# Channel attention as a stream of heads: float32 scores in 32-row tiles instead of bfloat16 parts stacked in DRAM

## The diff under test

q and k stay on the chip in float32, four heads in one operand, each in its own group of 32 partitions (3 slots for mask, bias and maximum, and 2 times 8 rows of channels, of which a per-partition factor keeps one head's for k). The projection matmuls write this layout from padded weights, and a second matmul of one-row operands adds the bias row. The score matmuls are float32 and use a 32-row tile of TensorE. The 32 heads of both rows form one stream: scores by query of heads t and t+1, then scores by key of heads t-14 and t-13. Scores by query have two banks as before, scores by key four single-head banks, of which one exponential takes two. The maxima are turned by matmuls against the identity into the slot's rows, and DVE adds them to q. x is loaded once for each row, straight into the place where the residual is added. The stacks, their DRAM scratch and the bfloat16 splits are gone. GpSimd clears the padded operands, and ACT copies q, k and v out of PSUM. TensorE begins with three 512-column matmuls on constants. The two condition products move into the stream. The loads for the feed-forward block and the GRU no longer wait for the attention; the 6 MB load to `big`, where the attention's operands now lie, waits for its last product with the values.

```diff
+GROUPS = 4
+HEADS0 = B * H
+RING0 = 2
+RING0_S = 4
+LAG0 = 14
+WARM = 3
...
-    stacks = m.ring[:].rearrange("p (s n) -> p s n", s=2)
-    q_st = stacks[:, 0, 0:4096].bitcast(BF16).rearrange("p (u h t) -> p u h t", u=2, h=H)
-    k_st = stacks[:, 1, 0:4096].bitcast(BF16).rearrange("p (u h t) -> p u h t", u=2, h=H)
...
+            load_x(sp, a, m, 0)
             sp.dma_start(mask[:, 0], a["cond_2048"][0:1].broadcast_to([P, D])).then_inc(mask_loaded[0], 16)
+            sp.dma_start(rows[32:33].rearrange("p u t -> p (u t)"), a["cond_2048"].rearrange("b d -> (b d)").unsqueeze(0)).then_inc(b_loaded, 16)
+            sp.dma_start(b0[32:33, :], a["L0_cond_b"].unsqueeze(0)).then_inc(b_loaded, 16)
+            sp.wait_ge(m.dma_x[0], 16)
+            sp.wait_ge(mask_loaded[0], 16)
+            sp.wait_ge(w_loaded, 32)
+            load_x(sp, a, m, 1)
             sp.dma_start(mask[:, 1], a["cond_2048"][1:2].broadcast_to([P, D])).then_inc(mask_loaded[1], 16)
             cond_load(sp, a, m)
             sp.dma_start(m.w_qkv1[:], a["L1_cond_W_qkv"].rearrange("(k p) n -> p k n", p=P)).then_inc(m.dma_w[0], 16)
             load_l1(sp, a, m)
+            load_gru(sp, a, m)
+            load_ffn(sp, a, m)
+            sp.wait_ge(pv_s, 4 * B)
             load_l2(sp, a, m)
             gru_sync(sp, out, gru)
...
+            def project(b, s, q_bank, k_bank, k_at):
+                if b == 0 and s == 0:
+                    pe.wait_ge(padded, 1)
+                    pe.wait_ge(m.dma_x[0], 16)
+                nc.tensor.matmul(bank(q_bank, 0, D), wq[:, s], row(m.X, b), start=True, stop=True).then_inc(qk_proj, 1)
+                if s == 0:
+                    pe.wait_ge(xk_s, b + 1)
+                    pe.wait_ge(rows_s, b + 1)
+                    if b == 0:
+                        pe.wait_ge(spread_s, 1)
+                nc.tensor.matmul(bank(k_bank, k_at, k_at + D), wk[:, s], xk[:, b], start=True, stop=False)
+                nc.tensor.matmul(bank(k_bank, k_at, k_at + D), spread_rows[0:33], rows[0:33, b], start=False, stop=True).then_inc(qk_proj, 1)
+            def values(b, at):
+                if b == 0:
                     pe.wait_ge(wv_loaded, 16)
                 for k in range(2):
+                    mm = nc.tensor.matmul(bank(at, k * P, (k + 1) * P), row(m.X, b)[:, k * P:(k + 1) * P], w3[:, 2], start=True, stop=True)
                 mm.then_inc(v_proj, 1)
...
+            def scores_by_query(n):
+                b, s, v, j = where(n)
+                if j == 0:
+                    if v == 0:
+                        pe.wait_ge(q1_s, SETS * b + s + 1)
+                    if b == 0 and s == 0:
+                        pe.wait_ge(k_first, v + 1)
+                    else:
+                        pe.wait_ge(k_later, PAIR * (SETS * b + s - 1) + v + 1)
+                if n >= RING0:
+                    pe.wait_ge(nmax_s, n - RING0 + 1)
                 for q in range(2):
+                    mm = nc.tensor.matmul(bank(A_BANKS[n % RING0], q * D, (q + 1) * D), q1[group(j), b, s, q * P:(q + 1) * P],
+                                          kk[group(j), b, s, v], start=True, stop=True, tile_position=(32 * j, 0))
+                mm.then_inc(by_query[j], 1)
...
+            def warm_up():
+                pe.wait_ge(warm_s, 1)
+                for _ in range(WARM):
+                    nc.tensor.matmul(bank(J_BANK), yraw[:, 0:P], yraw, start=True, stop=True)
+            def turn_max(f):
+                at = TURN_BANK(f)
+                pe.wait_ge(nmax_s, 8 * (f + 1))
+                for q in range(2):
+                    for j in range(GROUPS):
+                        mm = nc.tensor.matmul(m.ps[group(j), at, q * P:(q + 1) * P], nmax[:, f, j, q], m.ident,
+                                              start=True, stop=True, tile_position=(0, 32 * j))
                 mm.then_inc(mturned, 1)
+            def scores_by_key(n):
+                b, s, v, j = where(n)
+                if v == 0 and j == 0:
+                    pe.wait_ge(q2_s, SETS * b + s + 1)
+                if n >= RING0_S and n % PAIR == 0:
+                    pe.wait_ge(exp_s, (n - RING0_S) // PAIR + 1)
+                for k in range(2):
+                    mm = nc.tensor.matmul(bank(S_BANKS[n % RING0_S], k * D, (k + 1) * D), kk[group(j), b, s, v, k * P:(k + 1) * P],
+                                          q2[group(j), b, s], start=True, stop=True, tile_position=(32 * j, 0))
+                mm.then_inc(by_key[j], 1)
+            def channel_pv(g):
+                b, a_, r = g // 4, g % 4 // 2, g % 2
+                if g % 4 == 0:
+                    pe.wait_ge(v_evac, b + 1)
+                    if b > 0:
+                        pe.wait_ge(yraw_s, b)
+                pe.wait_ge(exp_s, 2 * g + 2)
+                for k in range(2):
+                    for j in range(4):
+                        mm = nc.tensor.matmul(m.ps[group(j), Y_BANK, a_ * D:(a_ + 1) * D], vz[:, b, k, 4 * (g % 4) + j],
+                                              prob[:, (4 * g + j) % 8, k], start=(r == 0 and k == 0), stop=(r == 1 and k == 1),
+                                              tile_position=(0, 32 * j))
+                mm.then_inc(pv_s, 1)
...
+            warm_up()
+            project(0, 0, S_BANKS[0], S_BANKS[1], 0)
+            project(0, 1, S_BANKS[2], S_BANKS[2], D)
+            for t in range(0, HEADS0 + LAG0, 2):
+                for n in (t, t + 1):
+                    if n < HEADS0:
+                        scores_by_query(n)
+                for n in (t - LAG0, t - LAG0 + 1):
+                    if n >= 0:
+                        scores_by_key(n)
+                if t == 2:
+                    values(0, Y_BANK)
+                if t == 6:
+                    cond_products(nc, pe, m, J_BANK, 0)
+                if t == 10:
+                    pe.wait_ge(m.cond_step, 1)
+                    turn_max(0)
+                if t == 12:
+                    pe.wait_ge(q2_s, 1)
+                    project(1, 0, J_BANK, J_BANK, D)
+                if t == 14:
+                    pe.wait_ge(k_later, 4)
+                    values(1, J_BANK)
+                if t == 16:
+                    pe.wait_ge(v_evac, 2)
+                    project(1, 1, J_BANK, J_BANK, D)
+                if t == 18:
+                    pe.wait_ge(k_later, 6)
+                    turn_max(1)
+                if t == 22:
+                    pe.wait_ge(q2_s, 2)
+                    cond_products(nc, pe, m, J_BANK, 1)
+                if t == 26:
+                    pe.wait_ge(m.cond_step, 5)
+                    turn_max(2)
+                if t == 32:
+                    select(0)
+                if t == 34:
+                    turn_max(3)
+                if t == 42:
+                    turn_x(0)
+                if t >= LAG0 + 4 and (t - LAG0) % 4 == 0:
+                    channel_pv((t - LAG0) // 4 - 1)
+            channel_pv(2 * 4 - 1)
             pe.wait_ge(m.dma_w[0], 32)
+            proj_qk(0)
             select(B - 1)
             proj_v(0)
...
+            def copy_q1(b, s, at):
+                act.wait_ge(qk_proj, 2 * (SETS * b + s) + (1 if b == s == 0 else 2))
+                if b == 0 and s == 0:
+                    act.wait_ge(variant_s, 1)
+                nc.scalar.activation(q1[:, b, s], bank(at, 0, D), ACT.Identity, bias=bias_slot).then_inc(q1_s, 1)
+            def copy_k(b, s, at):
+                for v in range(PAIR):
+                    nc.scalar.activation(kk[:, b, s, v], bank(at, D, 2 * D), ACT.Copy, scale=variant[:, v:v + 1]).then_inc(k_later, 1)
+            def copy_values(b, at):
+                act.wait_ge(v_proj, b + 1)
+                if b == 0:
+                    act.wait_ge(blocks_s, 1)
+                dst = vz[:, b].rearrange("p k (g r j) c -> p (k g) r j c", r=2, j=4)
+                src = bank(at, 0, D).rearrange("p (a r j d) -> p a r j d", a=4, r=2, j=4)
+                for r in range(2):
+                    ins = nc.scalar.activation(dst[:, :, r, :, 16 * r:16 * r + 8], src[:, :, r], ACT.Copy)
+                ins.then_inc(v_evac, 1)
+            def channel_exps(n):
+                for i in (n, n + 1):
+                    act.wait_ge(by_key[i % GROUPS], i // GROUPS + 1)
+                if n >= 8:
+                    act.wait_ge(pv_s, n // 4 - 1)
+                at = S_BANKS[n % RING0_S]
+                nc.scalar.activation(prob[:, n % 8:n % 8 + 2].rearrange("p n k t -> p n (k t)"), m.ps[:, at:at + 2], ACT.Exp).then_inc(exp_s, 1)
...
+            for g, n in enumerate(("WqT", "WkT")):
+                act.dma_start(w3[:, g], a[n]).then_inc(w_loaded, 16)
+            act.dma_start(w3[:, 2], a["WvT"]).then_inc(wv_loaded, 16)
             act.wait_ge(ident_s, 1)
             preload(ACT.Exp)
+            copy_q1(0, 0, S_BANKS[0])
+            copy_q1(0, 1, S_BANKS[2])
+            copy_k(0, 1, S_BANKS[2])
+            copy_values(0, Y_BANK)
+            for t in range(12, HEADS0 + LAG0, 2):
```

(177 more changed lines are left out.)

320 lines of the change are left out of this document (29 added, 291 removed).

## What the kernel has to compute

```python
def _L0_cond_ref(x, mask, Wq, Wk, Wv, b):          # x: [B, 128, 256]
    def proj(W):
        y = jnp.einsum('oc,bct->bto', W, x)
        return y.reshape(B, T, H, Dh).transpose(0, 2, 1, 3)   # H = 16, Dh = 8, T = 256
    Q, K, V = (proj(Wq), proj(Wk), proj(Wv))
    att = jnp.einsum('bhqd,bhkd->bhqk', Q, K) * (1.0 / math.sqrt(Dh))
    att = att + b[0]
    m = mask[:, None, None, :]
    att = att * m + (1.0 - m) * NEG_INF
    att = jax.nn.softmax(att, axis=-1)
    y = jnp.einsum('bhqk,bhkd->bhqd', att, V)
    ...

x = x + _L0_cond_ref(x, cond_2048, ...)   # channel attention, changed here
x = x + _L1_cond_ref(x, ...)              # token attention, 16 heads
x = x + _L2_cond_ref(x, ...)              # 16 heads of 128, then a feed-forward block
x = x + _L3_cond_ref(cond_2048, x, ...)   # GRU over 128 steps
```

## Where the time went without the edit

| quantity | before |
|---|---|
| time, median of 3 | 464.23 us (462.89 to 465.76) |
| profiled execution: its own time | 462.83 us |
| profiled execution: span of its slowest core (core 1) | 460.8 us |
| spans of the 8 cores | 451.4 to 460.8 us |
| mean granted TensorE clock by core | 0.919 to 0.996 |
| PE busy | 406.6 us (88%) |
| DVE busy | 284.2 us (62%) |
| ACT busy | 152.0 us (33%) |
| PE busy in 0 to 10, 10 to 20, 20 to 30, 30 to 40 us | 4.64, 0.00, 4.65, 4.71 us |
| PE busy in 40 to 50, 50 to 60, 60 to 70, 70 to 80 us | 5.90, 9.66, 9.29, 10.00 us |
| granted clock of core 1 in 80 to 90, 90 to 100, 100 to 110 us | 1.00, 0.83, 0.66 |
| DMA | 21.52 MB, mean 47 GB/s |

### Its profile

One profiled execution on the slowest core, in us unless ns is written; L12 is line 12 of the kernel. 1 busy time (PEld: TensorE's weight loads), 2 busy tenths in 40 slices (PEclk: granted clock), 3 DMA queues, 4 the chain that ended last, 5 costly groups with the idle time before them and its releaser, 6 DMA issues.

```text
span 460.8 us, 18680 instructions; the slowest of 8 cores (451.4 to 460.8 us)
## 1 busy us (share of the span) xinstructions
PE 406.6 (88%) x8388; PEld 313.7 (68%) x8388; DVE 284.2 (62%) x994; ACT 152.0 (33%) x606; POOL 29.0 (6%) x42
## 2 busy tenths in 40 slices
PE   4054999959689999988899999999999999999996
PEld 3011534425377899977887888888888888888885
DVE  3453551574345224423188888888888888888785
ACT  1000424636613322342433333333333333333332
POOL 8400000000002000211000000000000000000000
PEclk9999999987999999999999999999999999999999
DMA  2323435999000000000000000000000000000000
GB/s 70 118 85 89 181 110 174 358 243 316 5 0 1 3 0 1 1 0 2 1 4 6 4 3 5 4 4 6 4 3 5 4 4 4 6 4 3 5 4 24
DMA packets 12901, 21.52 MB, mean 47 GB/s; under 512 B 3314, under 2 KB 10454, under 8 KB 12566
## 3 DMA queue, kind: packets, MB, share of 16 engines
q1 hardware_dynamic: 12512, 20.24, 13.7%
q10 hardware_dynamic: 310, 0.10, 0.1%
HBM read 18.84 MB, written 1.44 MB: 44 GB/s over the span
## 4 chain that ended last, share of the span: by engine, by line
PE 66%; issue 5%; DVE 1%; POOL 0%; ACT 0%; POOLq 0%; DVEq 0%
PE ps L1733 24%; PE ps L1738 23%; PE ps L1343 6%; PE ps L1347 3%; PE ps L1390 2%; PE ps L1357 1%; PE ps L1378 1%; PE ps L1721 1%; PE ps L1563 1%; PE ps L1572 1%; PE ps L1367 1%; PE ps L1784 0%; POOL work L1533 0%; PE ps L1757 0%; ACT work L1432 0%
## 5 line engine op out<-in xcount | busy, mean ns | idle before, releaser
L1733 PE MATMUL ps<-gi,window 128*128 128x64 f32 (+1 forms) x768 | 119.7, 292 | 0.7 <-DVE gi L1822 0.7
L1738 PE MATMUL ps<-w_hh,cond_w 128*2 128x64 f32 x6144 | 109.8, 219 | 2.5
L1733 PEld LDWEIGHTS ps<-gi,window 128*128 128x128 f32 x768 | 95.3, 191 | 16.5 <-issue 3.7
L1738 PEld LDWEIGHTS ps<-w_hh,cond_w 128*2 128x2 f32 x6144 | 85.3, 85 | 25.4 <-DVE cond_w L1845 21.2
L1792 ACT ACTIVATE cond_w<-cond_w 128x4 f32<-128x4 f32 x128 | 26.6, 208 | 140.4 <-DVE cond_w L1835 140.4
L1830 DVE STREAM_TRANSPOSE cond_w<-ps 128x64 f32<-128x64 f32 x128 | 39.0, 304 | 14.2 <-PE ps L1733 7.6
L1835 DVE STREAM_TRANSPOSE cond_w<-ps 128x64 f32<-128x64 f32 x128 | 32.2, 252 | 16.9 <-PE ps L1738 14.2
L1837 DVE STREAM_TRANSPOSE cond_w<-ps 128x64 f32<-128x64 f32 x128 | 38.1, 298 | 0.0
L1842 DVE STREAM_TRANSPOSE cond_w<-cond_w 128x64 f32<-128x64 f32 x128 | 37.7, 295 | 0.0
L912 DVE TENSOR_REDUCE cols<-ps 128x2 f32<-128x512 f32 x32 | 21.2, 688 | 25.5 <-PE ps L403 25.0
L403 PE MATMUL ps<-ring 75*128 75x256 bf16 x64 | 18.5, 413 | 18.3 <-DMA ring<-k_scratch 17.1
(11 more groups left out here) (182 smaller groups left out, 422.7 us busy)
## 6 DMA issues: line engine op xcount, KB each, us to landing
big<-in_L_cond_qkv_w SPq DMA_DIRECT2D x1, 6144.0 KB, 26.0
ring<-in_L_cond_out_w SPq DMA_DIRECT2D x1, 2048.0 KB, 14.4
ring<-in_L_cond_ffn_w SPq DMA_DIRECT2D x2, 1024.0 KB, 14.1
cond_w<-in_L_cond_ada_w SPq DMA_DIRECT2D x1, 1536.0 KB, 6.8
ring<-q_scratch SPq DMA_DIRECT2D x4, 288.0 KB
ring<-k_scratch SPq DMA_DIRECT2D x4, 288.0 KB
k_scratch<-work SPq DMA_DIRECT2D x4, 192.0 KB, 6.1
w_qkv<-in_L_cond_W_qkv SPq DMA_DIRECT2D x1, 768.0 KB, 7.9
```

The source lines that it names most:

```text
L1733: mm = nc.tensor.matmul(m.ps[:, g + t % 2, 0:s.gi[:, c, f].free_size()], m.window[:, B * at:B * at + P], s.gi[:, c, f], start=True, stop=F ...
L1738: return nc.tensor.matmul(m.ps[SLAB * j:SLAB * j + B, g + t % 2, 0:w.free_size()], state, w, tile_position=(0, SLAB * j), skip_group_check ...
```

## Forecast, written ahead of the run

Bound first by a DRAM round trip, then by engines handing work to each other. Attention was to end near 53 us instead of 86 us: about 33 us off the path, 31 us kept, so 433 us, range 424 to 445 us.

## Timing with the edit

The edit saved 1.1% of the run time.

| | before | after |
|---|---|---|
| time, median of 4 runs | 464.66 us (462.89 to 465.76) | 458.66 us (456.76 to 460.82) |
| ratio to before | | 0.9887, 95% interval 0.9839 to 0.9934 |
| span of the slowest core | 460.8 us (core 1) | 454.9 us (core 5) |
| spans of the 8 cores | 451.4 to 460.8 us | 449.4 to 454.9 us |

The kernel is faster by 1.1%, about 6 us, where 31 us were forecast. The time lies above the range.

A forecast was written before the change was run, and what follows sets the result against it.

The forecast's parts named there:

- the sum: Attention's terms: first score at 9.5 us, opening 10, mixed 19, closing 8, other work about 6; end near 53 us.
- The DRAM round trip goes, and the first score comes at 9.5 us instead of 24.38 us: Start of the attention: loads, padding, projection and copies remain before the first score matmul; a gain of 15 us.
- A float32 matmul of 256 columns costs 0.21 us: Price of a score matmul on TensorE, about 0.21 us in a row of them, read from 8 in 1.97 us.
- A mixed step has 8 matmuls, so 1.7 us: Steps of two heads by query and two by key: 1.7 us plus 0.2 us for values; 9 at 2.1 us, 19 us.
- 7 opening steps at 1.5 us, 10 us in all: Start of the stream, scores by query alone: bound by DVE and the two banks, 10 us.
- Projections, copies, condition products and turned maxima add 6 us: Other work in the attention beside the opening, mixed and closing steps: about 6 us.
- The clock they are granted is my main uncertainty: Said of the later layers, which keep their work; no size was given.
- 7 closing steps at 1.1 us, 8 us in all: End of the stream, scores by key alone: one exponential takes 1.02 us of each step; 8 us in all.
- The 6 MB load costs nothing: Load to `big` after the attention: goes out near 53 us, lands by 80 us, needed near 98 us.
- The strongest way to the other side: Bank hand-overs in TensorE's fixed order stretch the steps, condition weights hold the stream 9 us: 466 us; slower by over 1%: 0.01.

## Afterwards

### Why the prediction was wrong

The main cause of the small gain: the new attention gives TensorE more time of work than the sum held, and on the slowest core it ran from about 14 to 48 us at half clock (granted 0.50). The float32 scores run as two records for each matmul (128 for 64), and with them and the projections TensorE was busy 92 to 100% from 20 to 40 us at a granted clock of 0.50. With one wide filler matmul in each of the seven opening steps the clock stayed at 1.00 and the kernel took 450.75 instead of 458.66 us. With the scores by query in bfloat16, one shorter record for each matmul, it took 450.98 us at the low clock, and with both changes 446.73 us. Which property of the work lost the clock (narrow tiles, short records, waits between them) was not separated.

- **The DRAM round trip goes, and the first score comes at 9.5 us instead of 24.38 us.** Right in mechanism: it came at 10.9 us, 1.4 us late.
- **A float32 matmul of 256 columns costs 0.21 us, "8 in 1.97 us".** This is the step that failed first. Those 8 were records, and the code issues 4 matmuls there; such a matmul is two records, an estimated 0.43 us at full clock (twice 0.21; from the second record of that row on, at 86.9 us in before, a new one starts every 0.22 us). The scores by query after are 128 records for 64 matmuls.
- **A mixed step has 8 matmuls, so 1.7 us.** Two errors that, by luck, nearly cancel at full clock: 16 records, not 8, but four row groups at once, so that a step of all 16 was done 1.16 us after its start and the next began after 1.91 us (2.1 us estimated). In that mixed step 16 records over four row groups took 1.16 us and would take an estimated 3.4 us one after another (16 times 0.21 us). The same is seen in the closing of after: the 16 records of L400 from 69.83 us start in fours, each four within about 0.06 us, and take 1.17 us. In the opening only two row groups had work.
- **7 opening steps at 1.5 us, 10 us in all.** They took 24.7 us (10.9 to 35.6), or about 18.0 us without the 6.7 us of TensorE in them for projections, values, condition products and turned maxima. A head's four records ran at half clock and held one of the two banks for 2.1 us, and VectorE's 0.69 us for the maximum came behind that, so a step took about 2.9 us once the clock was low. The forecast thought VectorE would bind here, but it waited 23.5 us for TensorE.
- **Projections, copies, condition products and turned maxima add 6 us.** This term was too small by 8.7 us, the largest single miss. On TensorE they took 14.7 us in the opening and mixed steps: projections 7.0, turned maxima 2.8, condition products 2.5, values 2.4 us. With the fillers, at full clock, the same work took 9.3 us. With 8.0 us of it taken out, the 9 mixed steps had 20.7 us, near the 19 us of the sum.
- **"The clock they are granted is my main uncertainty"** was said of the later layers, and the stream was priced at full clock. Granted were 0.50 from 20 to 40 us and 1.00 from 49 to 80 us. The opening and mixed steps with this other work took 53.4 us (10.9 to 64.3), against 35 us in the sum. Of these 18 us the fillers alone gave back 7.9 us. With them 1.00 was granted from 10 to 64 us, and they add work for TensorE and nothing else. A busy TensorE alone did not bring the clock up, though: the kernel without fillers shows it busy 9.16 and 10.00 of 10 us at 0.50.
- **7 closing steps at 1.1 us, 8 us in all.** They took 15.6 us at full clock, from 64.3 us to the next stage at 79.9 us. The groups by line of that stretch, after:

```profile
L686 ACT ACTIVATE big<-ps 128x1024 f32<-128x1024 f32 x8 | 8.0, 1023 | 7.6 <-PE ps L400 7.6
L400 PE MATMUL ps<-big 32*128 32x256 f32 x56 | 5.7, 400 | 0.0
L414 PE MATMUL ps<-big 128*32 128x256 f32 x68 | 4.7, 383 | 2.4 <-ACT big L686 2.4
...
L429 PE MATMUL ps<-work 128*128 128x256 f32 x8 | 2.0, 392 | 0.0
```

  ScalarE was idle half of it, waiting for the scores by key. On TensorE the scores (5.7 us), the products (4.7 us; the sum had 0.2 us a step of two heads, and a group of four heads took 1.07 us) and the selection of row 0 (2.0 us) stand in one queue with the exponentials between them. Issuing the products one step later left this stretch at 16.5 us from the last score by query, against 16.7 us. What would shorten it was not tried.
- **The 6 MB load costs nothing.** Right: issued at 80.00 us, landed after 20.8 us, used at 123.3 us. Nothing behind the attention changed: 331.6 us from that use to the end in both kernels.
- **The strongest way to the other side** had opening steps of 2.5 us, mixed ones of 4 us, closing ones of 2 us and 9 us of waiting for the condition weights, and came to 466 us. It was nearer to the measured 458.66 us than the forecast, in part by luck: a step took 2.6, 2.3 and 2.2 us, so the mixed ones were far shorter, TensorE did not wait for those weights on the slowest core, and the 14.7 us of other work were not in it. Its reason, bank hand-overs in TensorE's order, is part of what the opening shows; the clock and the doubled records were not in it.

The terms add up. The sum gave an end of the attention at 52.5 us; it came at 79.9 us, 27.4 us later: 1.4 us at the start, 18.4 us in the opening and mixed steps and the work between them, 7.6 us in the closing. The 18.4 us are 8.0 us in the opening steps, 1.7 us in the mixed ones and 8.7 us in the projections, values, condition products and turned maxima. Shown by runs are 11.9 us of the 18.4 us, with fillers and bfloat16 together. The remaining 6.5 us of it and the closing are read from the rows only.

The gain was also counted on the wrong ground. Before, the scores ran at half clock too, up to about 78 us: the selection of row 0 took 3.78 us at 75.34 us, and the same 8 records of row 1 took 1.97 us at 86.64 us (core 1; core 3 was granted 0.50 from 24 to 78 us and 0.99 from 78 to 90 us). The forecast took its price from the second, the only one at full clock.

```profile
75.34 3.78 PE L458 MATMUL ps<-work 128*128 128x256 f32 x8
```

From 24 to 44 us this cost the kernel before little, as TensorE was busy for 9.37 of the 20 us and waited for DRAM; from 50 to 80 us it was busy 93 to 100%. The forecast took away the waits and put work in their place that does feel the clock.

### What to carry to other kernels

Count the records of a matmul against the matmuls in the code before pricing it: a float32 one was two, each longer than a bfloat16 one (374 ns against 269 ns at the shortest), and with two banks in turn every hand-over pays for it (at a granted 0.50 a head's four records held a bank for 2.1 us, before the 0.69 us of the maximum). Price the small work between the steps from rows as well: here it was the term most out of size, 14.7 us against 6 us. When a change swaps waits for narrow float32 tiles, price its TensorE work at half clock (here 0.50 was granted from 14 to 48 us) unless a stretch of the same kind is seen at full clock, and try a few wide filler matmuls into an idle bank before reshaping the code: here seven gave 7.9 us, the whole change 6.0 us. Before a wait is taken out of an in-order queue, look whether what moves forward is made narrower by it: here 16 records over four row groups in 1.17 us became in part 8 over two in 1.14 us, and the closing took 16.5 us against 16.7 us.

### What the runs showed of the hardware

A granted clock of 1.00 also stands here where the durations are those of half clock. In before, core 1 is told as 1.00 from 24 to 44 us, core 3 as 0.50; core 1 first, then core 3:

```profile
24.00:44.00 20.00, 9.37 (x33) 2.72 (x33) 11.36 (x24) 0.27 (x1) 0.00 (x0) 1.00 0.27 85
```

```profile
24.00:44.00 20.00, 9.37 (x33) 2.72 (x33) 11.36 (x24) 0.27 (x1) 0.00 (x0) 0.50 0.26 85
```

Their busy times are the same to the last digit, and the mean matmul of L403 from 20 to 64 us is 413 ns on both. The durations say that both ran at the low level, as does the selection on core 1, which took 3.78 us at 75.34 us and 1.97 us at 86.64 us, both told as 1.00. The first microseconds of these kernels show it too. In the run with fillers one shape, 512 columns of float32 over 128 rows, took 644 ns in the stream and 1088 ns in the warm-up before it, where the records say 1.00 as well from 0 to 10 us (groups by line, 0 to 80 us):

```profile
L531 PE MATMUL ps<-work 128*128 128x512 f32 x14 | 7.9, 644 | 0.0
L380 PE MATMUL ps<-work 128*128 128x512 f32 x6 | 5.5, 1088 | 1.5 <-DVE work L876 1.5
```

In these runs the durations of one shape told the level also where the clock row did not: for 256 columns of float32 over 128 rows (L458) at the shortest 379 ns, and 796 ns at the longest, on core 1 of before, whose row says 1.00 for both; for the scores by query, at the shortest and the median, 374 and 629 ns in after, granted 0.50 in much of it, and 374 and 374 ns with fillers at 1.00.
